# Value projections of two attention layers moved from the projection stage into the attention's first row maxima

## The diff under test

The values leave the projection stages of layers a and b and become eight `value` steps of the attention's list, one for each chunk and half (four matmuls, one bank), spread evenly over the steps ahead of the first `mtr`. They take the banks 4 to 7 and the semaphores that they had. The first use of these banks by a score or `mtr` waits until all values are copied. SyncE's loads of the second half of the keys move ahead of the load of the fourth query slot, which waits for all value copies now. PE and SyncE start the attention after the count without the values (`A_BEFORE`); GpSimd still waits for the count with them (`A_COUNT`).

```diff
@@ Layer.plan
         self.steps += due[0][at:]
+        if not self.rope:
+            products = [("value", c, h) for c in range(NC) for h in range(BPC // 2)]
+            room = self.steps.index(("mtr", 0)) - 1
+            for i, step in reversed(list(enumerate(products))):
+                self.steps.insert(1 + i * room // len(products), step)
@@ build
-        BANKS = {... "p0": (4, 2), "p1": (4, 2), ...
+        BANKS = {... "p0": (4, 0), "p1": (4, 0), ...
...
-                D_COUNT[kind], A_COUNT[kind] = d_total, a_total
+                D_COUNT[kind], A_BEFORE[kind] = d_total, a_total
+                if not att[kind].rope:
+                    a_total += NC * BPC // 2
+                A_COUNT[kind] = a_total
@@ sync, attention
-                sp.wait_ge(a_free, A_COUNT[L_KEY[L.name]])
-                load_q(L, QRING - 1)
+                sp.wait_ge(a_free, A_BEFORE[L_KEY[L.name]])
                 load_k(L, 1, 0)
                 if not L.causal:
                     for c in range(1, NC):
                         load_k(L, 1, c)
+                sp.wait_ge(a_free, A_COUNT[L_KEY[L.name]])
+                load_q(L, QRING - 1)
@@ tensor, main
-                    token_major(lambda kk, i: HT[:, c, kk, blk(i)], lambda kk: W["v"][:, kk, :], KD, a_bank, a_ready)
@@ tensor, attention
-                pe.wait_ge(a_free, A_COUNT[L_KEY[L.name]])
+                pe.wait_ge(a_free, A_BEFORE[L_KEY[L.name]])
...
+                    if step[0] == "value":
+                        _, c, h = step
+                        W, b = (W0 if L is L0 else W1A)["v"], a_bank()
+                        for i in range(2):
+                            t0 = (2 * h + i) * P
+                            ins = over_k(bank(b, D, i * D), lambda kk: HT[:, c, kk, t0:t0 + P], lambda kk: W[:, kk, :])
+                        ins.then_inc(a_ready, 1)
                     if step in L.at:
                         e = L.at[step]
+                        if e == 0:
+                            pe.wait_ge(a_free, A_COUNT[L_KEY[L.name]])
@@ scalar
+            def take_values(c, h):
+                b0 = BPC * c + 2 * h
+                take(VV[:, b0:b0 + 2, :, 0:DH], ...).then_inc(a_free, 1)
...
-                if k in ("p0", "p1", "p2"):
+                if k == "p2":
                     for h in range(2):
-                        b0 = BPC * c + 2 * h
-                        take(VV[:, b0:b0 + 2, :, 0:DH], ...).then_inc(a_free, 1)
+                        take_values(c, h)
...
+                    if step[0] == "value":
+                        take_values(*step[1:])
```

More of the change, by code:

```diff
@@ L358, in build @@
         N_TRANSPOSED = 16
-        BANKS = {"in": (0, 0), "wt": (0, N_TRANSPOSED), "p0": (4, 2), "p1": (4, 2), "p2": (8, 3), "o0": (2, 2), "o1": (2, 2), "o2": (2, 2),
+        BANKS = {"in": (0, 0), "wt": (0, N_TRANSPOSED), "p0": (4, 0), "p1": (4, 0), "p2": (8, 3), "o0": (2, 2), "o1": (2, 2), "o2": (2, 2),
                  "ffn": (18, 0), "lin": (6, 2), "hyp": (2, 0), "hypout": (2, 0)}
-        D_COUNT, A_COUNT, HT_AT = {}, {}, []
+        D_COUNT, A_BEFORE, A_COUNT, HT_AT = {}, {}, {}, []
         NORM_OF = {}
@@ L998, in take @@
                 return sc.mul(dst, src, scale)
+            def take_values(c, h):
+                b0 = BPC * c + 2 * h
+                take(VV[:, b0:b0 + 2, :, 0:DH], lambda b: bank(b).rearrange("p (b h d) -> p b h d", h=H, d=DH)).then_inc(a_free, 1)
             def weight_copies():
@@ L1023, in main @@
                     take(CKV[:, c % 2, :], lambda b: bank(b)[0:LATENT]).then_inc(a_free, 1)
-                if k in ("p0", "p1", "p2"):
+                if k == "p2":
                     for h in range(2):
-                        b0 = BPC * c + 2 * h
-                        take(VV[:, b0:b0 + 2, :, 0:DH], lambda b: bank(b).rearrange("p (b h d) -> p b h d", h=H, d=DH)).then_inc(a_free, 1)
+                        take_values(c, h)
                 if k == "ffn":
```

## The computation

```python
# layer a
q = (x @ Wq).reshape(B, T, H, Dh); k = (x @ Wk)...; v = (x @ Wv)...
scores = einsum('bthd,bshd->bhts', q, k) * tril(ones)
out = einsum('bhts,bshd->bthd', softmax(scores / T ** 0.5), v) @ Wo
# layer b
q1, k1, q2, k2, v = split(x @ W_attn)
attn1 = einsum('bthd,bshd->bhts', q1, k1) * scale      # attn2 likewise
score = softmax(attn1 - lam * attn2)
out = (1.0 - LAMBDA_INIT) * einsum('bhts,bshd->bthd', score, v) @ W_proj
```

## Baseline

| | before |
|---|---|
| median of the runs | 2762.98 us |
| profiled execution, its own time | 2726.22 us |
| its span | 2724.5 us |
| PE / DVE / ACT / POOL busy | 2514.2 (92%) / 1836.6 (67%) / 1332.6 (49%) / 239.1 (9%) us |
| chain that ended last, by engine | PE 74%, DVE 13%, SPq 4%, ACT 3%, DMA 3%, issue 2% |
| value matmuls of a and b, 128x256 | 379 ns each at full clock |

### Its profile

The page is one execution under the profiler, slowest core; times in us unless marked ns, Lnnn a source line. Parts: engine busy times, 40 slices in busy tenths (PEclk is TensorE's granted clock), DMA queues, the critical chain, the costliest instruction groups (busy, mean ns, idle before and its releaser), DMA issues.

```text
span 2724.5 us, 46506 instructions
## 1 busy us (share of the span) xinstructions
PE 2514.2 (92%) x17992; PEld 1253.4 (46%) x17992; DVE 1836.6 (67%) x4042; ACT 1332.6 (49%) x2678; POOL 239.1 (9%) x767
## 2 busy tenths in 40 slices
PE   7699999989999998899999999976879999999995
PEld 5354444445655564244444444343345544444444
DVE  5557788815355535899999999658657676666508
ACT  2246677861111110388888888840035444455551
POOL 0332212110000000000000000000022111010100
PEclk9568799999999998599999999997789999999998
DMA  8410000000000006300000000002721000000000
GB/s 248 107 32 18 13 13 8 2 20 1 1 0 1 16 0 187 55 13 7 14 13 8 13 8 7 2 16 77 214 66 31 13 15 8 7 2 7 5 29 32
DMA packets 61407, 90.55 MB, mean 33 GB/s; under 512 B 13441, under 2 KB 25985, under 8 KB 61057
## 3 DMA queue, kind: packets, MB, share of 16 engines
q1 hardware_dynamic: 61184, 87.57, 11.6%
HBM read 54.76 MB, written 31.46 MB: 32 GB/s over the span
## 4 chain that ended last, share of the span: by engine, by line
PE 74%; DVE 13%; SPq 4%; ACT 3%; DMA 3%; issue 2%; POOL 0%; DVEq 0%; POOLq 0%; ACTq 0%
PE PS L953 19%; PE PS L885 14%; PE PS L740 13%; PE PS L924 11%; PE PS L935 7%; PE PS L842 4%; DVE MP L1292 3%; ACT PF L1054 3%; PE PS L933 2%; SPq L476 2%; DVE WC L1289 1%; DVE JUNK L1289 1%; DVE ST L1126 1%; SPq L487 1%; DVE KF L1133 1%
## 5 line engine op out<-in xcount | busy, mean ns | idle before, releaser
L1054 ACT ACTIVATE PF<-PS 128x512 f32<-128x512 f32 (+3 forms) x2304 | 1169.3, 560 | 618.2 <-PE PS L935 341.1
L1292 DVE TENSOR_REDUCE MP<-PS 128x2 f32<-128x1024 f32 x704 | 849.5, 1222 | 80.2 <-PE PS L885 74.6
L953 PE MATMUL PS<-PF,VX 128*32 128x256 f32 (+3 forms) x9216 | 708.4, 385 | 0.1
L885 PE MATMUL PS<-KFR,QRR 48*128 48x512 f32 (+3 forms) x1920 | 487.5, 512 | 55.5 <-DVE MP L1289 17.1
L924 PE MATMUL PS<-QRR,KFR 50*128 50x512 f32 (+3 forms) x1920 | 405.3, 418 | 30.6 <-DMA QRR<-MR 14.0
L885 PEld LDWEIGHTS PS<-KFR,QRR 48*128 48x128 f32 x1920 | 191.2, 199 | 406.7 <-issue 240.9
L953 PEld LDWEIGHTS PS<-PF,VX 128*32 128x32 f32 x9216 | 190.5, 110 | 337.0 <-issue 238.4
L924 PEld LDWEIGHTS PS<-QRR,KFR 50*128 50x128 f32 x1920 | 187.8, 192 | 113.3 <-ACT PF L1054 90.1
L740 PE MATMUL PS<-HT,WA 128*128 128x512 f32 x512 | 221.1, 592 | 0.0
L935 PE MATMUL PS<-WAR 128*128 128x512 f32 (+3 forms) x640 | 215.5, 418 | 0.0
L1289 DVE CUSTOM_DVE_ANT_0 JUNK<-PS,WB 128x512 bf16<-128x512 f32 (+2 forms) x224 | 131.3, 586 | 114.9 <-PE PS L885 99.5
(11 more groups left out here) (139 smaller groups left out, 2223.2 us busy)
## 6 DMA issues: line engine op xcount, KB each, us to landing
KFR<-parts_a_k SPq DMA_DIRECT2D x96, 64.0 KB, 3.1
KFR<-parts_b_k SPq DMA_DIRECT2D x96, 64.0 KB, 3.6
KFR<-parts_c_k SPq DMA_DIRECT2D x96, 64.0 KB, 3.1
QRR<-parts_a_q SPq DMA_DIRECT2D x78, 64.0 KB, 2.3
QRR<-parts_b_q SPq DMA_DIRECT2D x78, 64.0 KB, 2.3
QRR<-parts_c_q SPq DMA_DIRECT2D x78, 64.0 KB, 2.3
parts_a_q<-PF SPq DMA_DIRECT2D x8, 512.0 KB, 3.8
parts_a_k<-PF SPq DMA_DIRECT2D x8, 512.0 KB, 3.7
```

The source lines that it names most:

```text
L885: ins = mm(bank(slot + h, w), Q[rows, t0:t0 + P], KS[rows, o:o + w], start=True, stop=True)
L953: ins = mm(PS[32 * j:32 * j + 2 * DH, 7 * CH + t0:7 * CH + t0 + size], VX[:, v0:v0 + 2 * DH], PT[:, u % SETS, j, t0:t0 + size], start=firs ...
L1054: sc.activation(PT[:, u % SETS, j, off:CH], bank(4 + e % RING2, CH - off), ACT.Exp).then_inc(L.taken, 1)
L1292: ins = v.reduce_max(dst, src, AX.X)
```

## On the chip

Run time went up by 0.91%.

The kernel after takes 2780.38 us (median of 20 runs, 2756.68 to 2825.78) against 2755.87 us before (20 runs): ratio 1.0091, 95% interval [1.0066, 1.0117]. It is about 25 us slower. A ratio leaves disturbed runs out, so it need not be the quotient of the two medians.

What follows compares the result with a forecast made beforehand. Projections were taken as bound by query and key writes to DRAM, the second layer's maxima by DVE, then PE until the clock rises. Terms 14 + 4 = +18 us (0.65%) gave 2779 us, 8 in 10 between 2750 and 2800.

Steps and rivals of the forecast that it cites:

- No gain in the projections: Projection stages of both layers: they wait for query and key writes to DRAM, so 3.62 us of values leaving each chunk gain nothing.
- First layer, +14 us: First layer, first maximum to first score: values end near 106 us, query loads wait, scores start near 116 instead of 102.03.
- the price of the values there: First layer's maxima: eight value groups, 14.5 us at full clock, priced at 29 us at granted clock 0.5.
- Second layer, +4 us: Second layer's maxima: scores start about 7 us later, an earlier higher clock may return part; taken as +4 us.
- the delay at 7 us: Second layer's maxima: about 11 us of PE room for 29 us of values, so scores start about 7 us later.
- an early rise of the clock: Second layer: the higher clock comes some 27 us before 1150 and may return part of the 7 us.
- The stated way to the other side: Both layers: early clock lift runs the scores' first 27 us at full clock, about -12 us each, near 2742 us.

## Review

### Why the prediction was right or wrong

**The main cause.** The kernel is 0.91% slower because the second layer's value products stand in TensorE's order among maxima that already kept VectorE saturated, at a granted clock that is 0.50 in most of each group (a mean of 0.66 over the stretch): from its first maximum to its first score the second layer takes 64.0 us instead of 44.2, and VectorE waits 21.0 us for TensorE there instead of 0.9. With the second layer's values alone moved the stretch is 63.9 us and the ratio 1.011 [1.0067, 1.0152]; with the first layer's alone it is 44.2 us and the ratio 0.9965 [0.9924, 1.0006]. With the same products in steps of one matmul and TensorE kept busy until the stretch begins, which gave a mean clock of 0.97, it is 43.9 us and the ratio 0.9989 [0.9932, 1.0045]. The stretch accounts for 19.8 of the 25 us; the interval of the ratio is 18 to 32 us, so whether anything else was lost is not shown.

**The time.** Forecast were 2779 us and +18 us, the sum of +14 in the first layer and +4 in the second (added to the 2762.98 us known then, 18 us give 2781 and not 2779). Measured were 2780.38 us and +25 us in the medians. That the sum came out close is luck: both of its terms were mis-sized, in opposite directions.

**No gain in the projections: right.** The prediction said that those stages wait for writes to DRAM and not for the values. They became shorter by 0.8 and 1.0 us, where 14.5 us of TensorE work had left each layer.

**First layer, +14 us: wrong; it was +0.4.** The step that failed is the price of the values there, 29 us at half clock until a rise after some 27 us of dense work, with the last copy near 106 us. The first group took 3.78 us and each later one 1.99 us: the granted clock was 0.50 until the first group had run, 0.92 from 79.06 to 81.00 us and 1.00 from 80 to 90, and the stretch from the first maximum to the first score had a mean of 0.87 where it was 0.50 before. The values ended near 95 us, inside a wait that was there anyway, for SyncE's loads and then for the rows of the maxima; the moved query loads were issued in 2.64 us and not in about 6, and scores started at 102.42 us instead of 102.03. What the later values did shift is GpSimd's suffix sums, which begin at 96.85 us instead of 87.33; that held the masks and the second negated maxima up to 109.42 us and later and left TensorE idle 3.6 us, too little to show in the ratio of the run with this layer alone.

**Second layer, +4 us: mis-sized; it was +19.8.** The prediction had the right balance: TensorE idle for 11 of the 37 us in which VectorE is saturated, and 29 us of values at half clock to go there, which would have come to 18 us. The step that failed is what it then took off: it put the delay at 7 us, for which none of its rows gives a working, and let an early rise of the clock return part of it. No lasting rise came. The clock rose six times in the stretch, each time behind a value group, and was back at 0.50 before the next group had run (1.00 from 1090 to 1093 us, 0.50 from 1094 to 1095.83). After the change it has a mean of 0.66 there, the groups take 2.85 to 3.78 us, and the scores behind it, from 1150 to 1180 us, still run at 0.50, so nothing was returned there. Besides, TensorE could not even use its time: a group holds back the next maxima, VectorE runs dry for 1.9 to 3.2 us, and then TensorE waits until VectorE has emptied a PSUM slot, 13.7 us in all.

**The stated way to the other side** was a lift of the clock in both layers with little delay ahead of the scores. It came in the first layer alone, and the scores there still ran at half clock, 0.50 from 102.42 to 120 us, as the wait ahead of them came after the lift.

### What to carry to other kernels

Idle time of an engine in a stage that another engine saturates is room only at the clock that it has there, and only for pieces that, together with the next product that the saturated engine waits for, are shorter than what it has queued: with two PSUM slots of 1.2 us each for VectorE, groups of 2.0 to 3.8 us on TensorE starved it. Work that runs free on an engine that waits for DMA, at full clock, gains little by leaving that place: here 14.5 us of products left for 1.0 us. Where products are moved all the same, look at the granted clock of the place they come to, and try small steps and a warm start together, since each alone left 58 to 67 us of a stretch that both together made 44.

### What the runs showed of the hardware

That TensorE is busy does not by itself give it the full clock. With the second layer's values in steps of one matmul it was busy 64.12 of 66.64 us, and the granted clock was 0.50 (1.2 GHz) to the end. The same steps, entered at full clock, ran at 1.00 for 39.7 us, until after the last of them, with TensorE busy 37.38 us: this stream kept the level at which it was entered. Whole groups entered at full clock did not keep it; their stretch had a mean of 0.73.

In the kernel after, TensorE had waited about 9 us ahead of the maxima in both layers, and the clock was 0.50 through the first value group of 3.78 us and full behind it. In the first layer it stayed full, with TensorE busy 10.00 of 10 us from 80 to 90 us. In the second layer it fell again inside the next group, behind a stretch from 1090 to 1093 us in which TensorE was busy 1.34 of 3.00 us. That these waits are what brought the clock down was not tried by itself, and busy time alone does not explain the run that stayed at 0.50.

The Trainium skill, "TensorE: Matmul & The Clock Gate", section "What's actually happening", says that the gate sets the rate by how busy the engine has been recently. The trace of the kernel after agrees with it, in the fall after the idle time ahead of the second layer's maxima and in the rise behind the first group. The run with steps of one matmul, busy 64.12 of 66.64 us at 0.50, differs, and there the measurement decides.
